# Rstd rows by DMA, edge masks on GpSimd, softmax denominators by a 0/1 product, and the up direction's coefficients first, in an attention and butterfly layer

## The edit

Six things change. The rstd rows of units 2, 3 and 4 go from `compact` to memory and come back, repeated over the partitions, as two DMAs; TensorE no longer spreads them. The mask of slots 16 to 40 is a multiplication of the exponentials' edge columns by 0 or 1 on GpSimd, which stands between exponential and values. The denominators are spread by one product with a 0/1 matrix for each half of the heads, VectorE divides in place in the layout of the sums, and Wo (rearranged, with zero rows) is applied from there in four products; two turns, `o_turn` and `attn_turn`, are gone. The high stages use operations with a coefficient per partition as scalar, eight narrow ones instead of four products and a sum. The coefficients of the up direction are loaded first and used first, and the steps have new slots. The warm products ahead of the attention are 40 instead of 20, and each gelu of the first half waits for its own product, into a bank of its own.

```diff
-STEPS = ((("spread", 2), 0), (("spread", 3), 1), (("spread", 4), 5), (("up_lo", 0), 7), (("up_lo", 1), 9), (("up_mid", 0), 13), (("up_mid", 1), 15),
-         (("up_turn", 0), 24), (("up_turn", 1), 25), (("down_mid", 0), 27), (("down_mid", 1), 28), (("down_lo", 0), 33), (("down_lo", 1), 34), (("o_turn", 0), 36),
-         (("attn_turn", 0), 37), (("wo", 0), 38), (("x1_turn", 0), 40))
+STEPS = ((("up_lo", 0), 0), (("up_lo", 1), 1), (("up_mid", 0), 5), (("up_mid", 1), 6),
+         (("up_turn", 0), 23), (("up_turn", 1), 24), (("down_mid", 0), 26), (("down_mid", 1), 27), (("down_lo", 0), 30), (("down_lo", 1), 31), (("den", 0, 0), 35),
+         (("den", 0, 1), 36), (("wo", 0), 38), (("x1_turn", 0), 40))
 FIRST_WARM = 18
-WARM = 20
+WARM = 40
+POOL_EDGES = range(16, 41)
+NO_EDGES = range(0)
...
-            sp.dma_start(wo_sb[:, :], wo).then_inc(tail_loaded, 16)
+            sp.dma_start(edge_keep[:, :], edge_lead).then_inc(lead_loaded, 16)
+            sp.dma_start(lo_sb[:, 0, :, :, :], lo_coef[:, 0, :, :, :]).then_inc(up_coef_loaded, 16)
+            sp.dma_start(mid_sb[:, 0, :, :, :], mid_coef[:, 0, :, :, :]).then_inc(up_coef_loaded, 16)
+            sp.wait_ge(up_coef_loaded, 16 * 2)
+            sp.dma_start(up_feat[:, :, :], up_x).then_inc(up_loaded, 16)
+            sp.dma_start(hi_sb[:, :, :, :, :], hi_coef).then_inc(hi_coef_loaded, 16)
+            sp.dma_start(down_feat[:, :, :], down_x).then_inc(down_loaded, 16)
+            sp.dma_start(lo_sb[:, 1, :, :, :], lo_coef[:, 1, :, :, :]).then_inc(down_coef_loaded, 16)
+            sp.dma_start(mid_sb[:, 1, :, :, :], mid_coef[:, 1, :, :, :]).then_inc(down_coef_loaded, 16)
+            sp.dma_start(wo_sb[:, :, :], wo).then_inc(tail_loaded, 16)
...
+            def spread_rows():
+
+                sp.wait_ge(rms_done, 2)
+                sp.dma_start(rms_rows.rearrange("r c n -> c r n"), compact[:, STRIP_AT[2]:STRIP_AT[NU]]).then_inc(rms_stored, 16)
+                sp.wait_ge(rms_stored, 16)
+                for a in (0, 1):
+                    rows = rms_rows.rearrange("r c n -> r (c n)")[a * PAIRS:(a + 1) * PAIRS, :]
+                    sp.dma_start(rms_wide[a * HROWS:(a + 1) * HROWS, :, :].rearrange("p c n -> p (c n)"), rows[None, :, :].broadcast_to([HD, PAIRS, STRIPS * LATE_STRIP])).then_inc(rms_spread, 16)
+
             for i in range(1, NU):
+                if i == 2:
+                    spread_rows()
...
-                elif k == "o_turn":
+                elif k == "den":
+                    t, b = s[1], s[2]
+                    if t == 0 and b == 0:
+                        pe.wait_ge(dens_ready, 1)
+                    m = fill(s)
+                    pe.wait_ge(sums_taken, 1 + QT * t + b)
+                    full(s, pe.matmul(m[:, 0:NQ], den_rows[:, :], sums_of(t, b), start=True, stop=True))
+                elif k == "wo":
                     t = s[1]
+                    pe.wait_ge(tail_loaded, 16 * 3)
                     m = fill(s)
+                    pe.matmul(m[:, 0:D], xT_sb[:, t * P:(t + 1) * P], ident[:, :], start=True, stop=False)
                     for blk in range(H // GH):
-                        pe.wait_ge(sums_taken, 1 + QT * t + blk // HALVES)
-                        ins = by_strips(m[:, blk * P:(blk + 1) * P], o_sb[:, t, blk * P:(blk + 1) * P], ident[:, :])
-                    full(s, ins)
-                elif k == "attn_turn":
-                    taken(("o_turn", s[1]))
-                    full(s, by_strips(fill(s)[:, 0:P], attn[:, s[1], :], ident[:, :]))
-                elif k == "wo":
-                    pe.wait_ge(tail_loaded, 16 * 3)
-                    q = slice(s[1] * P, (s[1] + 1) * P)
-                    m = fill(s)
-                    residual(m, xT_sb[:, q])
-                    taken(("attn_turn", s[1]))
-                    for c in range(STRIPS):
-                        rows = slice(32 * c, 32 * (c + 1))
-                        ins = pe.matmul(m[rows, 0:D], attnT[:, q][:, rows], wo_sb[:, :], start=False, stop=True)
+                        taken(("den", t, blk // HALVES))
+                        ins = pe.matmul(m[:, 0:D], o_sb[:, t, blk * P:(blk + 1) * P], wo_sb[:, blk, :], start=False, stop=(blk == H // GH - 1))
                     full(s, ins)
...
+            def scores(sl, cut):
...
-                        pe.matmul(ps_s[:, 2 * s + b, i * w:(i + 1) * w], kq[rows, sl.first + i, keys],
-                                  kq[rows, sl.first + i, EDGE * kt:NQ], start=(i == 0), stop=False)
+                        ins = pe.matmul(ps_s[:, 2 * s + b, i * w:(i + 1) * w], kq[rows, sl.first + i, keys],
+                                        kq[rows, sl.first + i, EDGE * kt:NQ], start=(i == 0), stop=(sl.n in cut and i == sl.used - 1))
                 for b in (0, 1):
+                    if sl.n in cut:
+                        continue
...
+                if sl.n in cut:
+                    pe.wait_ge(edges_cut, cut.index(sl.n) + 1)
+                else:
+                    pe.wait_ge(exp_done, sl.n + 1)
...
             def finish():
-                step(("o_turn", 1))
+                step(("den", 1, 0))
+                step(("den", 1, 1))
                 taken(("up_turn", 1))
                 taken(("x1_turn", 0))
                 for b in range(HB):
-                    ins = pe.matmul(hidden_bank(0, b), up_w[:, b * P:(b + 1) * P], x1T[:, 0:P], start=True, stop=True)
-                ins.then_inc(hid_made, 1)
-                step(("attn_turn", 1))
+                    pe.matmul(hidden_bank(0, b), up_w[:, b * P:(b + 1) * P], x1T[:, 0:P], start=True, stop=True).then_inc(hid_made, 1)
                 step(("wo", 1))
...
+            link(pool.memset(den_rows[:, :], 0.0))
+            by_strip = den_rows[:, :].rearrange("p (c r) -> p c r", c=STRIPS)
+            pool.affine_select(out=by_strip, in_=by_strip, compare_op=ALU.not_equal, fill=1.0, base=-HD, pattern=[[-32, STRIPS], [0, 32]], channel_multiplier=1).then_inc(dens_ready, 1)
...
+            pool.wait_ge(up_coef_loaded, 16 * 2)
+            link(ins)
+            lo_stage(0, 0)
...
+            for i in range(1, LO):
+                lo_stage(0, i)
+            widen(widen_lo, lo_ready, 0)
+            for i in range(MID):
+                mid_stage(0, i)
+            widen(widen_mid, mid_ready, 0)
+            pool.wait_ge(down_coef_loaded, 16 * 2)
+            for i in range(LO):
+                lo_stage(1, i)
+            widen(widen_lo, lo_ready, 1)
+            for i in range(MID):
+                mid_stage(1, i)
+            widen(widen_mid, mid_ready, 1)
...
+            def power(i):
+                t = NORMS[i]
                 pool.wait_ge(var_ready, i + 1)
                 pool.tensor_tensor(rstd[:, t:t + 1], lnv[:, t:t + 1], minus_half[:, :], ALU.pow).then_inc(rstd_ready, 1)
+
+            with pool.If(flag < 1):
+                pool.wait_ge(keep_ready, 1)
+                for n in POOL_EDGES:
+                    sl = slots[n]
+                    pool.wait_ge(exp_done, n + 1)
+                    edge = prob[:, n % NPROB, :, 0:sl.used * sl.w].rearrange("p b (h q) -> p b h q", q=sl.w)[:, :, :, 0:EDGE]
+                    pool.tensor_tensor(edge, edge, edge_keep[:, None, None, :].broadcast_to([P, 2, sl.used, EDGE]), ALU.mult).then_inc(edges_cut, 1)
+                    if n == place_at["wo", 0] + 1:
+                        power(0)
+            with pool.If(flag > 0):
+                power(0)
+            for i in range(1, len(NORMS)):
+                power(i)
...
-                    r = full(("spread", u))
+                    dve.wait_ge(rms_spread, 16 * 2)
+                    r = rms_wide[:, :, STRIP_AT[u] - STRIP_AT[2]:STRIP_AT[u + 1] - STRIP_AT[2]]
...
+                    a = amp[:, c].rearrange("p (s n) -> p s n", s=STRIPS)
+                    dve.scalar_tensor_tensor(out=a, in0=r, scalar=K_UP, in1=a, op0=ALU.mult, op1=ALU.mult).then_inc(normed, 1)
...
-                def by_pair(t, i):
-                    v = t.rearrange("p (h l) f -> p h l f", l=2)
-                    return v[:, :, i, :] if bit == 0 else v[:, i, :, :]
-                ta = hi_a[:, 0:HB * n].rearrange("p (b f) -> p b f", b=HB)
-                tb = hi_b[:, 0:HB * n].rearrange("p (b f) -> p b f", b=HB)
-                for i, t in ((0, ta), (1, tb)):
+                pairs = ((0, 1), (2, 3)) if bit == 0 else ((0, 2), (1, 3))
+                parts_of = [t[:, 0:HB * n].rearrange("p (b f) -> p b f", b=HB) for t in (hi_a, hi_b)]
+
+                def coef(at, o, i):
+                    m = o_step * o + i_step * i
+                    return hi_sb[:, d, bit, at, m:m + 1]
+
+                for at, (i0, i1) in enumerate(pairs):
                     for o in (0, 1):
-                        m = o_step * o + i_step * i
-                        ins = dve.tensor_tensor(by_pair(t, o), by_pair(x, i), hi_sb[:, d, bit, :, m:m + 1].broadcast_to([P, 2, n]), ALU.mult)
```

(126 more changed lines are left out.)

44 lines of the change are left out of this document (10 added, 34 removed).

## The computation

```python
def _L0_attn_ref(x, Wq_amp, Wk_amp, Wq_phi, Wk_phi, Wv, Wo, score_log_scale):
    q_amp = _split_heads(softplus(x @ Wq_amp.T))           # 16 heads of 8, S = 2048, D = 128; k_amp alike
    q_phi = _split_heads(math.pi * jnp.tanh(x @ Wq_phi.T)) # k_phi alike
    q_amp = q_amp / jnp.sqrt(jnp.mean(q_amp * q_amp, axis=-1, keepdims=True) + 1e-6)   # k_amp alike
    q_cos, q_sin = q_amp * jnp.cos(q_phi), q_amp * jnp.sin(q_phi)                      # k alike
    scores = (einsum('bhqd,bhkd->bhqk', q_cos, k_cos) + einsum('bhqd,bhkd->bhqk', q_sin, k_sin)) / math.sqrt(8)
    scores = scores * jnp.exp(score_log_scale)[None, :, None, None]
    attn = softmax(where(tril, scores, -inf), axis=-1)
    out = einsum('bhqk,bhkd->bhqd', attn, _split_heads(x @ Wv.T)).transpose(0, 2, 1, 3).reshape(B, S, D_MODEL)
    return out @ Wo.T

def _L0_ffn_ref(x, W_exp, b_exp, up_weights, up_bias, down_weights, W_con, b_con, down_bias):
    h = x @ W_exp + b_exp                                  # to 512 features
    h = gelu(butterfly(h, up_weights, 512) + up_bias)      # 9 stages of 2x2 maps of features i and i ^ 2**stage
    h = butterfly(h, down_weights, 512)
    return h @ W_con + b_con + down_bias

x = layernorm(x + attention(x))
x = layernorm(x + ffn(x))
```

## The kernel as it stood

| | |
|---|---|
| median of 3 runs | 93.72 us (93.61 to 94.45) |
| the profiled execution: time, span of the slowest core | 94.3 us, 92.7 us |
| busy share of the span: PE, DVE, ACT, POOL | 84%, 66%, 62%, 45% |
| chain that ended last: PE, DVE, DMA, issue | 37%, 16%, 16%, 14% |
| exponentials of the attention (ACT) | 34.9 us busy in 42, 13.4 us idle before them |
| mask products (PE, L516) | 84 of them, 8.0 us busy |
| first slot's scores begin; last slot's values end | 27.89 us; 76.88 us |
| third spread between the slots (PE) | 1.10 us |
| granted clock of PE, 28 to 33 us | 0.66 of full speed, 1.00 from there to 86 us |
| high stages of the up direction (DVE) | from 47.67 to 52.82 us |
| GpSimd's last butterfly matrix ends | 51.05 us |

### One profiled run, no edit

One profiled execution on the slowest core, in us unless ns is written; L12 is line 12 of the kernel. 1 busy time (PEld: TensorE's weight loads), 2 busy tenths in 40 slices (PEclk: granted clock), 3 DMA queues, 4 the chain that ended last, 5 costly groups with the idle time before them and its releaser, 6 DMA issues.

```text
span 92.7 us, 3676 instructions; the slowest of 8 cores (91.3 to 92.7 us)
## 1 busy us (share of the span) xinstructions
PE 77.5 (84%) x1367; PEld 51.0 (55%) x1367; DVE 61.2 (66%) x130; ACT 57.1 (62%) x85; POOL 41.9 (45%) x90
## 2 busy tenths in 40 slices
PE   1987949999919999999999999978897976779910
PEld 1753425599907836544544567645675564647800
DVE  4699797599999699829989898937212323232440
ACT  0525569997994487789889987774545653030400
POOL 4996008998789889779879000000000200001220
PEclk9999999999997599999999999999999999999995
DMA  0988927003620740000055004156200000000011
GB/s 10 275 164 234 254 64 250 7 7 91 188 71 0 191 148 7 0 7 0 15 157 174 0 11 115 33 141 175 63 7 0 11 0 7 0 7 0 4 41 34
DMA packets 7226, 6.87 MB, mean 74 GB/s; under 512 B 1314, under 2 KB 6308, under 8 KB 7204
## 3 DMA queue, kind: packets, MB, share of 16 engines
q1 hardware_dynamic: 6628, 6.32, 24.4%
q10 hardware_dynamic: 576, 0.27, 1.4%
HBM read 2.91 MB, written 0.13 MB: 33 GB/s over the span
## 4 chain that ended last, share of the span: by engine, by line
PE 37%; DVE 16%; DMA 16%; issue 14%; SPq 6%; ACT 6%; DVEq 1%; POOLq 1%; POOL 1%; ACTq 0%
DMA xT_sb<-xT 8%; PE ps_o L538 8%; PE ps_m L377 6%; PE ps_s L511 6%; PE ps_m L396 5%; DMA kq_words<-parts 4%; DMA kq_words<-first_parts 4%; SPq L338 2%; PE ps_s L370 2%; DVE hi_a L948 2%; DVE hi_b L948 2%; DVE up_feat L950 2%; ACT L727 1%; DVE up_feat L1008 1%; ACT soft L661 1%
## 5 line engine op out<-in xcount | busy, mean ns | idle before, releaser
L696 ACT ACTIVATE prob<-ps_s 128x960 f32<-128x960 f32 (+11 forms) x42 | 34.9, 862 | 13.4 <-PE ps_s L516 13.1
L538 PE MATMUL ps_o<-prob,v_ext 128*9 128x256 f32 (+15 forms) x512 | 23.1, 281 | 0.3 <-issue 0.3
L837 POOL TENSOR_TENSOR rstd<-lnv,minus_half 128x1 f32<-128x1 f32 x4 | 2.2, 555 | 36.8 <-DVE lnv L987 36.8
L511 PE MATMUL ps_s<-kq_words 64*128 64x256 f16 (+15 forms) x256 | 15.2, 224 | 3.0 <-DMA kq_words<-first_parts 2.0
L511 PEld LDWEIGHTS ps_s<-kq_words 64*128 64x128 f16 x256 | 6.6, 94 | 14.0 <-issue 13.9
L538 PEld LDWEIGHTS ps_o<-prob,v_ext 128*9 128x9 f32 x512 | 8.3, 89 | 4.3 <-issue 0.8
L516 PE MATMUL ps_s<-one_hot,mask_keys 64*128 64x32 bf16 (+5 forms) x84 | 8.0, 184 | 0.1
L708 ACT ACTIVATE hidT<-ps_s,up_bias_sb 128x128 f32<-128x128 f32 x8 | 2.3, 368 | 8.1 <-PE ps_s L589 4.6
L370 PE MATMUL ps_s<-xT_sb,w_sb 128*128 128x512 f32 (+1 forms) x12 | 5.1, 534 | 1.0 <-DMA xT_sb<-xT 1.0
L783 POOL TENSOR_TENSOR lo_wide<-lo_mat,over 128x128 f32<-128x128 f32 x8 | 5.4, 700 | 0.3
L402 PE MATMUL ps_m<-zeros 128*128 128x256 bf16 x18 | 3.6, 390 | 1.9 <-DVE zeros L1038 1.9
(11 more groups left out here) (151 smaller groups left out, 159.5 us busy)
## 6 DMA issues: line engine op xcount, KB each, us to landing
kq_words<-parts SPq DMA_DIRECT2D x18, 128.0 KB, 2.5
xT_sb<-xT SPq DMA_DIRECT2D x4, 256.0 KB, 6.1
kq_words<-first_parts SPq DMA_DIRECT2D x6, 128.0 KB, 2.6
lo_sb<-lo_coef SPq DMA_DIRECT2D x1, 512.0 KB, 7.4
kq_words<-parts SPq DMA_DIRECT2D x6, 64.0 KB, 2.3
up_feat<-up_x SPq DMA_DIRECT2D x1, 258.0 KB, 3.0
w_sb<-w_in ACTq DMA_DIRECT2D x2, 128.0 KB, 4.7
down_feat<-down_x SPq DMA_DIRECT2D x1, 256.0 KB, 2.7
```

Of the source, the lines that this page charges most:

```text
L511: pe.matmul(ps_s[:, 2 * s + b, i * w:(i + 1) * w], kq[rows, sl.first + i, keys], kq[rows, sl.first + i, EDGE * kt:NQ], start=(i == 0), sto ...
L538: ins = pe.matmul(ps_o[32 * j:32 * j + VW, blk // HALVES, at + a:at + NQ], v_ext[:, sl.kt, h, :], prob[:, sl.n % NPROB, h % 2, col:col + s ...
L696: ins = act.activation(prob[:, sl.n % NPROB, :, 0:n], ps_s[:, 2 * s:2 * s + 2, 0:n], ACT.Exp, scale=DOWN)
```

## A guess before measuring

It took TensorE to bound the start of the attention loop, with TensorE and ScalarE level in the middle and ScalarE's 34.9 us then the bound. The sum was 93.7 - 6.2 - 1.0 = 86.5 us, range 84.0 to 89.8.

## On the chip

Slower: a run takes 16.6% more time than it did.

The changed kernel takes 111.53 us (109.44 to 113.36, 4 runs), the kernel before 94.09 us beside it (93.61 to 94.57). The ratio is 1.166, with a 95% interval of 1.148 to 1.185: 15.6 us more by the ratio. In some runs cores of one die stand at a lower granted clock and the time is longer: the ratio is that of the other runs, and the kernel with rows, turns and masks undone, in whose every run some cores stood near 0.83, is read by its other cores against those of the kernel before on the same chip.

What follows compares the result with a forecast made beforehand.

Steps and rivals of the forecast that it cites:

- The start: Start of the attention loop: removing TensorE's rstd spreads and keeping its clock up with 20 more warm products gains about 4 us.
- The rows land near 41 us: Rows' trip through memory before units 2, 3 and 4: ready at 27, store 2.5 and read 5 us behind unit 1's placement.
- From the rows VectorE needs 18 us to unit 3's last split: Middle of the attention: from the rows' arrival near 41 us, VectorE needs about 18 us to unit 3's last split.
- unit 3's landing at 62.5 us: Middle of the attention: after its last split, placing takes 3.8 us, so unit 3 lands near 62.5 instead of 65.
- Masks on GpSimd: Middle of the attention: 25 masks moved to GpSimd free 2.8 us of TensorE time, of which perhaps 1 us shows.
- The end: After the last values: 0/1 products, two wide reciprocals and multiplies replace two turns and a copy, about 1 us less.
- Each high stage 1.1 us shorter: Four high stages: narrower operations with per-partition scalars replace two 128x256 products and a wide sum, saving 1.1 us in each.
- The way to the slower side: Rows near 50 us or GpSimd's edges late: TensorE waits before unit 2 and later units, 95 us; given little, slower 0.05.

## Looking back

### Why the prediction was wrong

It forecast 86.5 us, a gain of 7.2 us, and the kernel became 15.6 us slower by the ratio of 1.166. The main cause is that two replacements put on the critical path were priced far too low. The rstd rows sent through memory made TensorE wait 7.23 us in the middle of the attention, and the new way of the denominators put reciprocals of 128x256, 1.76 us each, where one of 128x16 had taken 0.26. With the rows alone spread by TensorE again the kernel took 103.9 us (ratio 1.086), with the former denominators alone 103.9 us (1.084), and with both together the ratio came down to 1.015 (1.000 to 1.030). The third loss is the edge masks on GpSimd: with them alone back on TensorE the ratio was 1.123 (1.113 to 1.132). That there are three losses is surer than their sizes. By the ratios they are 7.5, 7.7 and 4 us, by the median core's span 6.3, 4.9 and 2.9 us, and which of the first two is the larger stays open.

- *The start: four microseconds gained by taking the spreads off TensorE and keeping its clock.* TensorE did gain them: it finished slot 23 at 48.5 us, when before slot 24 began at 52.6. The gain went into the wait that followed, and it was not there to be had: the first up turn (the step `up_turn`, which TensorE does at slot 23) needs an input that VectorE had ready at 52.1 us in the kernel before and at 52.2 us with the rows spread by TensorE. The step took TensorE for the only bound of this stretch. The first scores, behind 20 more warm products, began 0.8 us later.
- *The rows land near 41 us, with 2.5 us for the store and 5 for the read.* This step failed first. The store was sent only at 33.2 us, behind unit 1's placements, and took 4.13 us, the read 7.7 from its first issue, and the rows were there at 45.1 us, while VectorE stood idle for 7 us. The order was seen and the two durations were guessed below what they are, with no row for either direction through memory.
- *From the rows VectorE needs 18 us to unit 3's last split.* It needed 23 (45.2 to 68.2 us), 3.0 us of them waiting for the down products of TensorE, which was late and, up to 61.3 us, at half clock.
- *The rows matter through unit 3's landing at 62.5 us.* The wait came much earlier: the up turn had been set at slot 23, ahead of unit 2's first slot, and its input is made after unit 2 on VectorE. TensorE stood from 48.5 to 55.8 us. That it came from the rows is shown, together with the order of work that goes with them: with the rows spread by TensorE again the wait was gone, and the distance from the first scores to slot 24 fell from 29.0 to 24.4 us.
- *The lowered clock was left out.* After the wait TensorE had a granted clock of 0.50, 1.2 GHz, for 5.4 us. Filling the wait with products of zeros brought the full clock and 1.9 us in the stretch to slot 36, but no gain in the total that four runs between 108.75 and 116.63 us could show. After 63 us the median core has 10.2 us more at 0.50 where the kernel before had none; what that costs was not measured apart.
- *Masks on GpSimd show about 1 us of gain.* The bound by ScalarE was seen, and the 1 us was still too much: slots 20 to 23 followed each other in 0.71 us instead of 0.72. In all the masks on GpSimd lost some 3 to 4 us (ratio 1.166 to 1.123 when undone). A multiplication of 0.3 to 0.8 us was put between each exponential and its values, and GpSimd's order made the first layernorm's power wait 1.6 us behind an edge. The latter is seen in the trace; how the rest divides between latency, waits in the last slots and the clock was not measured apart.
- *The end is about 1 us shorter with 0/1 products and wide reciprocals.* It grew from 15.4 to 19.0 us, and with the turns back it was 14.6. The turns did go. The term that was missed is the reciprocal: no size was given for it, and it took almost 7 times the 0.26 us of the narrow one, for sixteen times the columns.
- *Each high stage 1.1 us shorter.* They took 2.2 us instead of about 2.6 (for the two of the up direction 51.17 to 55.51 us, before 47.67 to 52.82): 0.4 us each.
- *The way to the slower side: rows at 50 us.* The kind of failure was named, but 9 us of delay were thought necessary, and 4 us were enough. Even without them TensorE would have waited: VectorE took 10.3 us from the rows to the input of the up turn, so that rows at 41 us give it at about 51.3, an estimate from these rows, when TensorE was free at 48.5. The price of the wide reciprocals at the end was no part of this way.

Nothing else of the change moved the time as a whole by an amount that these runs resolve: with rows, denominators and masks all undone, cores at a clock of at least 0.96 took 91.1 us against 91.25.

### What to carry to other kernels

Work taken off the engine that looks busiest is worth only as much as the producers of its inputs can follow: before crediting it, write down when each input of the steps that now come earlier is ready, here the high stages behind unit 2 behind the rows. Give a transfer through memory, a wide reciprocal, and a small operation between two engines a measured price per size before they are put on the path; three plausible replacements cost about 7, 6 and 3 us here. And when an engine takes on a second stream in order, look for what now stands behind what, as the power behind the edges.

### What the runs showed of the hardware

The reciprocal costs by column: 1.756 us for 256 columns and 0.26 us for 16 make (1756 - 260) / 240 = 6.2 ns for each column more, while a multiply took 0.43 us for 256 and 0.29 us for 128 columns (these with an operand in PSUM), 1.1 ns for each. The Trainium skill, "VectorE: DVE Perf Modes", section "First, the fixed hardware budget", says that the reciprocal is an iterated divide with a repeat count of 8; the ratio of 5.6 here points the same way.

A store of 160 KB took 4.13 us from its issue to its landing, a read of 640 KB in two DMAs of rows of 5 KB 7.7 us from the first issue: the read moved about 85 GB/s, when the loads in the first 10 us of the kernel before moved up to 275 GB/s in a slice of the page.
